# Two moves in ScalarE's sequence: the second weight tile's high part in block 1, and one piece of statistics from block 1 to block 0

## What was changed

In block 1 `high` of tile 1 is called ahead of the statistics `x1_piece` and `x_piece`, rather than behind them. Piece 3 of the next image's statistics is taken in block 0, and block 1 has none. All other engines keep their sequences, and ScalarE issues the same instructions, in another order.

```diff
@@ -624,16 +624,18 @@
                     if im.before and j == 1:
                         split(im.n - 1, 1 - im.parity, 0, 1)
                         split(im.n - 1, 1 - im.parity, 1, 0)
+                    if j == 1 and nxt:
+                        high(g, 1, (buf + 1) % 2)
                     if j >= 1 and im.here:
                         x1_piece(im.n, im.parity, j - 1)
                     if j < 5 and im.after and not second:
-                        for piece in ((0,1,2),(3,),(4,5),(6,7),())[j]:
+                        for piece in ((0, 1, 2, 3), (), (4, 5), (6, 7), ())[j]:
                             x_piece(im.n + 1, 1 - im.parity, piece)
                     if im.before and j > 1:
                         split(im.n - 1, 1 - im.parity, j, 1)
                     if j == 4 and im.after:
                         root(0, im.n + 1)
-                    if nxt:
+                    if j != 1 and nxt:
                         high(g, 1, (buf + 1) % 2)
                     if im.before and j == 1:
                         split(im.n - 1, 1 - im.parity, 1, 1)
```

## The program it belongs to

```python
# layer 0: taps whose weights depend on the pixel
n = _gn(x)
t = relu(batchnorm(einsum('bchw,oc->bohw', n, w1)))            # 256 -> 64
weight = einsum('bchw,oc->bohw', t, w2) + b2                   # 64 -> 9 taps x 16 groups
x = x + (weight.reshape(B, 16, 1, 9, H, W) * patches(n)).sum(axis=3).reshape(B, C, H, W)
# layer 1: a 3x3 convolution with the signs of the weights
x = x + conv3x3(_gn(x), scale * sign(real_w))                  # 256 -> 256
```

## Where the time went without the edit

| what | value |
|---|---|
| median of three runs | 2026.3 us |
| the profiled execution: its own time, its span | 2025.35 us, 2023.4 us |
| TensorE matmuls (PE) busy | 1970.7 us, 97% |
| VectorE (DVE) busy | 1814.1 us, 90% |
| GpSimd (POOL) busy | 1670.2 us, 83% |
| ScalarE (ACT) busy | 1241.6 us, 61% |
| chain that ended last, by engine | PE 77%, DVE 11%, issue 6%, ACT 4% |
| mean of one ACTIVATE of the statistics (L464) | 888 ns |
| waits of PE at L990 for DVE at L778 in the first 150 us | 10, together 1.62 + 0.48 + 6 x 0.53 + 1.18 + 2.71 = 9.2 us |
| the same wait, starts in the steady part (timeline) | 641.42, 762.54, 1004.75, 1246.96, 1368.06 us, 0.65 us each |

### Its profile

How to read it: one execution, slowest core, us unless ns; L and a number is a source line. 1 busy time by engine, 2 the same in 40 slices (tenths; PEclk the granted TensorE clock), 3 DMA queues, 4 the chain that set the end, 5 groups by cost and what they waited for, 6 DMA issues and landing times.

```text
span 2023.4 us, 32560 instructions
## 1 busy us (share of the span) xinstructions
PE 1970.7 (97%) x10820; PEld 959.8 (47%) x10820; DVE 1814.1 (90%) x2101; ACT 1241.6 (61%) x2120; POOL 1670.2 (83%) x792
## 2 busy tenths in 40 slices
PE   7969999999999999999999999999999999999999
PEld 3434444444444444444444444444444444444455
DVE  7998999998999989899998999989899998999866
ACT  6776575665757566575765757666575755745431
POOL 3799888888888888888888888888888888888861
PEclk9979999999999999999999999999999999999999
DMA  4100202011020200202011020200202021000001
GB/s 183 64 1 19 92 28 92 28 49 72 29 92 19 92 30 28 92 28 92 29 65 56 28 93 28 83 28 28 93 29 92 28 77 43 28 28 29 28 37 55
DMA packets 36149, 107.88 MB, mean 53 GB/s; under 512 B 2960, under 2 KB 30704, under 8 KB 31984
## 3 DMA queue, kind: packets, MB, share of 16 engines
q1 hardware_dynamic: 35952, 105.55, 13.6%
HBM read 54.16 MB, written 51.38 MB: 52 GB/s over the span
## 4 chain that ended last, share of the span: by engine, by line
PE 77%; DVE 11%; issue 6%; ACT 4%; POOL 1%; DMA 0%; DVEq 0%; SPq 0%; ACTq 0%; POOLq 0%
PE PS L1024 59%; PE PS L990 5%; PE PS L1005 4%; PE PS L979 3%; PE PS L1173 3%; DVE PROD L743 3%; ACT JUNK_X L464 2%; DVE WZ L778 2%; PE PS L1053 2%; DVE PROD L745 1%; DVE HL L786 1%; POOL X L435 1%; DVE T L771 1%; DVE PROD L747 1%; ACT PS L533 1%
## 5 line engine op out<-in xcount | busy, mean ns | idle before, releaser
L1024 PE MATMUL PS<-HL,CW 128*128 128x456 f16 (+1 forms) x7560 | 1547.0, 354 | 1.0
L435 POOL TENSOR_TENSOR X<-X,PROD 128x912 f32<-128x912 f32 x630 | 1337.9, 2124 | 89.2 <-POOL X L435 46.4
L1024 PEld LDWEIGHTS PS<-HL,CW 128*128 128x128 f16 x7560 | 708.9, 97 | 721.2 <-issue 75.1
L522 ACT ACTIVATE WH<-PS,B,MASK 96x456 f16<-96x456 f32 x336 | 243.7, 725 | 310.7 <-PE PS L990 308.3
L464 ACT ACTIVATE JUNK_X<-X 128x784 f16<-128x784 f32 (+1 forms) x464 | 410.9, 888 | 11.0 <-POOL X L435 10.6
L743 DVE TENSOR_TENSOR PROD<-PS,XN 128x2736 f32<-128x2736 f32 x112 | 336.6, 3005 | 56.5 <-PE PS L1005 38.0
L435 POOL TENSOR_TENSOR X<-PROD 128x912 f32<-128x912 f32 x105 | 223.5, 2129 | 156.6 <-DVE PROD L743 156.5
L750 DVE TENSOR_TENSOR PROD<-PS,XN 128x1824 f32<-128x1824 f32 x112 | 230.1, 2055 | 59.1 <-PE PS L1005 44.7
L511 ACT ACTIVATE T<-PS,BNF 64x228 f16<-64x228 f32 x224 | 120.3, 537 | 251.8 <-PE PS L979 248.7
L778 DVE SCALAR_TENSOR_TENSOR WZ<-PS,B,WH 96x456 f16<-96x456 f32 x336 | 228.4, 680 | 19.7 <-ACT WH L522 19.4
L745 DVE TENSOR_TENSOR PROD<-PS,XN 128x1824 f32<-128x1824 f32 x112 | 229.5, 2049 | 1.9 <-POOL X L435 1.9
(11 more groups left out here) (81 smaller groups left out, 986.9 us busy)
## 6 DMA issues: line engine op xcount, KB each, us to landing
out_dram<-X SPq DMA_DIRECT2D x111, 448.0 KB, 2.9
X<-x_dram SPq DMA_DIRECT2D x30, 1568.0 KB, 9.8
X<-x_dram SPq DMA_DIRECT2D x4, 784.0 KB, 6.5
X<-conv_w_dram SPq DMA_DIRECT2D x1, 2304.0 KB, 11.7
out_dram<-X SPq DMA_DIRECT2D x2, 224.0 KB, 1.9
X<-w2t_dram SPq DMA_DIRECT2D x1, 144.0 KB, 7.2
SEL<-sel_dram SPq DMA_DIRECT2D x1, 72.0 KB, 6.6
GAVG<-group_avg_dram SPq DMA_DIRECT2D x1, 64.0 KB, 8.0
```

Source lines behind the costliest of these rows:

```text
L435: pool.tensor_tensor(acc, PROD[:, 0, :, :] if i == 1 else acc, PROD[:, k, :, :], ALU.add).then_inc(added, 2 if i == 1 else 1)
L522: act.activation(WH[:, buf, :], PS[0:TPT * WROWS, WTILE, 0:WIDE], ACT.Identity, bias=B2[:, 2, i:i + 1], scale=MASK[:, :]).then_inc(high_re ...
L1024: ins = pe.matmul(PS[:, CONV + o, rows], CW[:, t, k, P * o:P * (o + 1)], HL[:, h, t, tap_of(b, k)][:, rows], start=first, stop=last)
```

## A guess before measuring

TensorE, busy for 97% of the span, was taken to bound the kernel. Removing 13 waits (8.5 us) and a small wait (1 to 2 us), about 10 us in all, gave 2016.5 us, range 2013.5 to 2022.

## Measured

The edit saved 0.82% of the run time.

The changed kernel took 2010.24 us (median of four, 2009.82 to 2011.64), beside 2027.13 us for the kernel before (median of four). The ratio is 0.9918, with a 95% interval of 0.9901 to 0.9935: 16.9 us faster. The profiled execution had a span of 2008.4 us, 15.0 us less than before. The executions of the kernel before lie between 2025.89 and 2028.23 us, so the 1.9 us between 15.0 and 16.9 are within their spread.

The account below looks back on a forecast made before the run.

Parts of the forecast that it names:

- VectorE's 1.17 us: VectorE's idle time before the low part of tile 1, waiting for ScalarE's late high part; forecast to vanish.
- TensorE's 0.65 us: TensorE's wait at tile 2, start of block 2; forecast to go completely, 13 of 0.65 us, 8.5 us.
- the small one ahead of it: Small TensorE wait for the products just ahead of the 0.65 us wait; forecast to go, worth 1 to 2 us.
- The piece moved to block 0: Two ACTIVATEs, 1.8 us, added to block 0; high part ends about 978.3, VectorE wants it 978.33: nothing or 0.1 us.
- The way to a loss: Late high part in block 0 delays VectorE, roots, scales, splits; 1 us in 13 images, 2029 us; over 0.2% slower: 0.03.

## Afterwards

### Why the prediction was wrong in size and right in its cause

The main cause of the measured outcome: in block 1 of 13 images ScalarE wrote the high part of tile 1 too late, VectorE waited 1.17 us for it, and since VectorE had no slack at the start of block 2, TensorE fell behind by 1.22 us each time. The change takes that away: 13 x 1.22 = 15.9 us, of which 15.0 us are seen in the spans (2023.4 to 2008.4 us), the rest being a start-up that was 0.9 us longer. The medians differ by 16.9 us. With the high part's move alone TensorE's steady part was that of the whole change, matmul for matmul.

- **Where and why: right.** The forecast said that the wait was ScalarE's doing and that VectorE's 1.17 us and TensorE's 0.65 us would vanish in each of 13 images. Both did: the rows of idle shrank by 8.8 us for that wait and 1.3 us for the small one ahead of it, as forecast. With either part of the change alone the kernel took 2012.3 us, and the steady part was that of the whole change.
- **The size: this step failed.** The forecast priced the gain at TensorE's rows of idle time, 13 x 0.65 = 8.5 us and 1 to 2 us for a small wait ahead of it, about 10 us, hence 2016.5 us with a low end of 2013.5. The stretch of TensorE from the first broadcast of block 2 to tile 0 of block 3 took 7.98 us before and 6.76 after: 1.22 us per image where the rows showed 0.15 + 0.65. So 13 x 0.42 = 5.5 us of the gain stood in no row of idle of PE. A part of it could be seen beside them in the trace of before: behind the second broadcast the convolution's weight loads stood idle for 0.34 us until VectorE's low half (L786) came, against 0.20 us with the change, with no idle time on PE's row.
- **Why rows of idle time say too little here.** A matmul's row lasts 354 ns, but in a stream they start closer together. Timeline of the changed kernel, 18 of them up to the next broadcast:

```profile
603.74 3.64 PE L1026 MATMUL PS<-HL,CW 128*128 128x456 f16 x18
607.30 0.37 PE L1007 MATMUL PS<-WZ,SEL 32*128 32x456 f16 x3
```

  They start within 607.30 - 603.74 = 3.56 us, 198 ns apart, at a granted clock of 1.00, the same as in the stretches compared above. A matmul that starts up to 354 - 198 = 156 ns late therefore still meets the end of the one before, and the row says that there was no wait. The missing 0.42 us lies in three places: 0.10 us up to the second broadcast, 0.15 behind it, where no row shows any, and 0.17 at tile 0 of block 3. The Trainium skill, "TensorE: Matmul & The Clock Gate", section "Step-by-step: what each phase is for", says that the drain of one matmul overlaps the fill of the next, so that the spacing in a stream is shorter than one matmul's latency. These rows agree with that.
- **The number that would have served stood beside it.** The forecast read VectorE's 1.17 us and used it only to say that it was more than 0.65. VectorE's rows of before, from its wait at 998.32 on, show it working back to back up to tile 2:

```profile
996.53 0.62 DVE L786 TENSOR_TENSOR HL<-PS,HL 128x448 f16<-128x448 f32 x1
998.32 0.69 DVE L778 SCALAR_TENSOR_TENSOR WZ<-PS,B,WH 96x456 f16<-96x456 f32 x1 [1.17 <-ACT WH L522]
998.93 2.99 DVE L743 TENSOR_TENSOR PROD<-PS,XN 128x2736 f32<-128x2736 f32 x1
1001.85 0.61 DVE L786 TENSOR_TENSOR HL<-PS,HL 128x448 f16<-128x448 f32 x1
1002.49 0.80 DVE L771 SCALAR_TENSOR_TENSOR T<-T,PS 64x228 f16<-64x228 f16 x2
1003.32 0.69 DVE L793 SCALAR_TENSOR_TENSOR X<-PS,CSC,X 128x448 f32<-128x448 f32 x1
1003.92 0.68 DVE L778 SCALAR_TENSOR_TENSOR WZ<-PS,B,WH 96x456 f16<-96x456 f32 x1
```

  The low part of tile 2 ended at 1003.92 + 0.68 = 1004.60, and TensorE started on tile 0 of block 3, which waits for it, at 1004.75. After, the low part ends at 996.86 and TensorE starts at 997.06, now without a wait: the 0.20 us between the two are 0.05 more than the 0.15 of before, so VectorE is just in time and its lateness passes on almost whole. With the high part in the middle of the last piece, as before the change, and behind one more piece, VectorE idled for 0.33, 1.17 and 2.85 us, and TensorE lost 0.39, 1.22 and 2.90 us.
- **The piece moved to block 0: right.** It was to cost nothing or a tenth of a microsecond. The high part there ends 0.13 us before VectorE takes it, and with the piece put back into block 1 the matmuls of the steady part kept their distances within 0.02 us.
- **Not seen: the two parts do the same thing.** The forecast treated them as one gain and one small risk. Moving the piece alone also brings the high part in front of VectorE's need, so that either part would have been enough (2012.29 and 2012.30 us).
- **The way to a loss** was a high part in block 0 that holds up VectorE and the roots behind it. It did not come about: VectorE took that high part without a wait. The 0.13 us are all that is left, though, and nothing here shows what a later high part in block 0 would cost.

### What to carry to other kernels

Price a removed wait by start-to-start times: between the same two instructions in the stretch with the wait and in one without it, or by the lateness of the engine that caused it, less its slack. Idle time on a row of matmuls is a lower bound, and in this case two thirds of the true stall. When an engine off the bottleneck has no slack, waits and then works back to back up to the bottleneck's next need, take its idle time as the price (here it was right within 0.06 us). And when a change has two parts that shorten the same wait, expect the gain of one.

### What the runs showed of the hardware

Start-up takes a different time from run to run. At 160 us the traces of the four experiments lie 1.6 to 2.4 us behind that of the changed kernel, and the kernel before lies 0.9 us ahead of it. In the two places looked at here, where traces part by more than 1 us, TensorE's granted clock differs. Windows of the changed kernel and then of the one with the high part's move alone, 124 to 126 us (busy us and count per engine, PEclk, DMA share, GB/s):

```profile
124.00:126.00 2.00, 2.00 (x19) 1.71 (x18) 2.00 (x3) 1.54 (x3) 1.92 (x2) 1.00 0.00 0
```

```profile
124.00:126.00 2.00, 2.00 (x11) 2.00 (x11) 2.00 (x3) 1.62 (x2) 2.00 (x1) 0.50 0.00 0
```

The granted clock was 1.00 (2.4 GHz) in one and 0.50 (1.2 GHz) in the other. The 24 one-column matmuls that sum the weights there took 2.73 and 4.68 us:

```profile
122.96 2.73 PE L1039 MATMUL PS<-ONES,X 128*128 128x1 f32 x24
```

```profile
123.25 4.68 PE L1039 MATMUL PS<-ONES,X 128*128 128x1 f32 x24
```

The two kernels give TensorE the same matmuls in the same order, and TensorE had idled for 1.18 and 1.17 us ahead of the two matmuls before these. In the changed kernel the clock fell to 0.50 only behind them (0.57 from 126 to 128 us), in the other during them (0.93 from 122 to 124 us). These matmuls also took 2.73 us in the kernel before and in the one with the high part in the middle of the last piece, whose clock was 1.00 up to 124 and 126 us.

The place is not always this one. The kernel with the high part in the middle of the last piece lost 1.6 us between 97 and 102 us instead, where its granted clock was 0.80, 0.50 and 0.84 in three windows of 2 us and that of the changed kernel 1.00. That it is the clock alone was not tested, nor what makes it fall earlier in one execution. All of it lies before 160 us, so it shifts the time by some 2 us and the price per image not at all: the 1.22 us came out as 1.22 or 1.23 us in each of the 13 images.
